# Attention over chosen tokens as masked 32x32 TensorE products with a joint softmax of eight heads

**Profiler page.** One profiled execution on the slowest core, in us unless ns is written; L12 is line 12 of the kernel. 1 busy time (PEld: TensorE's weight loads), 2 busy tenths in 40 slices (PEclk: granted clock), 3 DMA queues, 4 the chain that ended last, 5 costly groups with the idle time before them and its releaser, 6 DMA issues.

```text
span 976.7 us, 40447 instructions
## 1 busy us (share of the span) xinstructions
PE 841.5 (86%) x16787; PEld 700.8 (72%) x16818; DVE 706.3 (72%) x2172; ACT 627.8 (64%) x1289; POOL 73.0 (7%) x87
## 2 busy tenths in 40 slices
PE   6999669999999999999999898958667788888875
PEld 3444569999999999999998797824555555565653
DVE  2346457777777777777777587765979999999993
ACT  2545636666666666666665455338786788888885
POOL 0000000000000000000000000771000111111110
PEclk9999979999999999999999999969978999999997
DMA  9500000000000000000000022003000000000001
GB/s 331 204 1 0 3 1 4 4 2 0 0 0 0 0 0 0 0 0 0 0 1 4 3 113 95 1 1 130 1 1 2 2 23 21 21 11 21 21 22 33
DMA packets 10500, 26.34 MB, mean 27 GB/s; under 512 B 1088, under 2 KB 7488, under 8 KB 9280
## 3 DMA queue, kind: packets, MB, share of 16 engines
q1 hardware_dynamic: 10432, 25.38, 7.1%
HBM read 21.18 MB, written 4.19 MB: 26 GB/s over the span
## 4 chain that ended last, share of the span: by engine, by line
PE 35%; DVE 25%; ACT 15%; issue 10%; POOL 2%; DVEq 1%; DMA 1%; ACTq 1%; SPq 0%
PE bank L625 17%; PE bank L669 7%; PE bank L1697 3%; ACT area_x L1746 3%; PE bank L1178 2%; ACT area_s L1737 2%; DVE shi L820 2%; DVE h L817 2%; ACT area_s L707 2%; POOL h L1405 2%; ACT tc L714 2%; ACT area_x L1731 1%; DVE area_x L1815 1%; DVE area_x L845 1%; DVE res L862 1%
## 5 line engine op out<-in xcount | busy, mean ns | idle before, releaser
L625 PE MATMUL bank<-shi,area_h 128*128 128x64 f16 x4096 | 200.0, 194 | 8.7 <-DVE shi L820 8.7
L625 PE MATMUL bank<-area_x,area_w 128*128 (+1 forms) x6144 | 202.3, 194 | 4.7 <-issue 3.6
L625 PEld LDWEIGHTS bank<-shi,area_h 128*128 128x128 f16 x4096 | 189.8, 99 | 10.9 <-DVE shi L820 9.6
L625 PEld LDWEIGHTS bank<-area_x,area_w 128*128 128x128 f16 x6144 | 191.4, 98 | 6.1 <-issue 5.5
L707 ACT ACTIVATE area_s<-bank,tiny 128x256 f32<-128x256 f32 x256 | 107.0, 468 | 113.8 <-PE bank L625 112.5
L625 PE MATMUL bank<-slo,area_h 128*128 128x64 f16 x2048 | 138.9, 194 | 0.0
L625 PEld LDWEIGHTS bank<-slo,area_h 128*128 128x128 f16 x2048 | 126.7, 99 | 0.0
L669 PE MATMUL bank<-area_x,area_w 128*128 128x256 f16 x576 | 72.9, 277 | 19.7 <-DVE area_x L845 17.1
L817 DVE SCALAR_TENSOR_TENSOR h<-area_s,tc 128x128 f32 (+1 forms) x128 | 37.3, 291 | 59.2 <-ACT tc L714 59.2
L802 DVE SCALAR_TENSOR_TENSOR area_s<-area_s 128x128 f32<-128x128 f32 x128 | 36.8, 288 | 53.6 <-ACT area_s L707 53.6
L1645 PE MATMUL bank<-area_w,area_x 128*128 128x512 bf16 x225 | 59.9, 383 | 17.0 <-ACT area_x L1769 11.1
(11 more groups left out here) (260 smaller groups left out, 1687.3 us busy)
## 6 DMA issues: line engine op xcount, KB each, us to landing
h<-in_xt SPq DMA_DIRECT2D x8, 512.0 KB, 12.4
out_xt<-res SPq DMA_DIRECT2D x16, 256.0 KB, 2.5
area_w<-in_wqkv SPq DMA_DIRECT2D x1, 3072.0 KB, 11.2
area_x<-in_low SPq DMA_DIRECT2D x8, 256.0 KB, 11.8
h<-in_wh SPq DMA_DIRECT2D x2, 1024.0 KB, 14.5
h<-in_wx SPq DMA_DIRECT2D x2, 1024.0 KB, 15.7
area_s<-in_wsm SPq DMA_DIRECT2D x2, 768.0 KB, 8.1
area_h<-in_wo SPq DMA_DIRECT2D x1, 1024.0 KB, 11.3
```

Of the source, the lines that this page charges most:

```text
L625: mm = pe.matmul(gbank(l, s)[:, b * N:(b + 1) * N], w[:, k, b * P:(b + 1) * P], src(k), start=False, skip_group_check=True, stop=(last and ...
```

**Old kernel.**

| what | before |
|---|---|
| median of 3 runs | 975.27 us (974.43 to 975.43) |
| the profiled execution's own time | 978.51 us |
| its span in the trace | 976.7 us |
| mean granted TensorE clock | 0.966 of full |
| PE busy | 841.5 us (86%) |
| DVE busy | 706.3 us (72%) |
| ACT busy | 627.8 us (64%) |
| POOL busy | 73.0 us (7%) |

**Task.**

```python
def _forward(x, Wg, Wq, bq, Wkv, bkv, Wo, bo, ln_g, ln_b):
    cap = s_len // n_head                            # 64 // 16 = 4
    t = h = jnp.transpose(x, (1, 0, 2))              # 64 positions, 64 tokens, 256
    probs = jax.nn.softmax(h @ Wg, axis=-1)
    _, idx = jax.lax.top_k(jnp.transpose(probs, (0, 2, 1)), cap)
    idx = jnp.sort(idx, axis=-1)
    hg = jnp.transpose(jnp.take_along_axis(h[:, None, :, :], idx[..., None], axis=2), (1, 0, 2, 3))
    q = jnp.einsum('hbcd,hde->hbce', hg, Wq) + bq[:, None, None, :]
    kv = jnp.einsum('hbcd,hde->hbce', hg, Wkv) + bkv[:, None, None, :]
    k, v = jnp.split(kv, 2, axis=-1)                 # 64 features a head
    att = jnp.einsum('hbid,hbjd->hbij', q, k) * scale    # 4 x 4 for each position and head
    p = jax.nn.softmax(att, axis=1)                  # over the 64 positions
    av = jnp.einsum('hbij,hbjd->hbid', p, v)
    ao = jnp.einsum('hbid,hde->hbie', av, Wo) + bo
    outs = jnp.zeros_like(t).at[b_ids, tok].add(ao)  # back to the tokens
    y = t + outs                                     # then a layer norm
```

**Change tried.** The projection now has features on partitions for q and k (two heads of 64 features, 256 columns of position and token) and tokens on partitions for v. Scores come from TensorE: for each pair of heads, 32 consecutive columns (8 positions of 4 tokens) of k against the same 32 of q, so that 8 blocks of 4x4 on the diagonal are wanted and the others are masked by `own_time` and summed away by VectorE. The softmax is worked out for eight heads at a time (G is 0 or 1), on 32 partitions, and its weights are spread to masked 32x32 blocks, which TensorE multiplies by v. The value products' results are copied by ScalarE and VectorE in halves, and so are those of `wo`. GpSimd has no products of the attention any more; it adds the layer norm's bias to `res`, which ScalarE did. The order of the gathered columns changes from (token of four, head) to (head, token), written by the copy of the turned one-hot matrices. In each group G there are 64 score products and 64 value products.

```diff
-        bqkv = view(area_s, 4096, NH // 2, 3 * DH)
+        prep = view(area_s, 4096, NT, NH, CAP)
...
+            for m in range(4):
+                project(pe, m)
+            score_products(pe, 0)
+            project(pe, 4)
+            scores_turned(pe, 0)
+            project(pe, 5)
+            project(pe, 6)
+            weights_turned(pe, 0)
+            project(pe, 7)
+            score_products(pe, 1)
             pe.wait_ge(sg("ld_wo"), 16)
-...
-            pe.wait_ge(sg("ao"), KB * NP_)
+            weighted(pe, 0)
+            outputs(pe, 0)
+            scores_turned(pe, 1)
+            outputs(pe, 1)
+            outputs(pe, 2)
+            weights_turned(pe, 1)
+            outputs(pe, 3)
+            weighted(pe, 1)
+            for m in range(4, NP_):
+                outputs(pe, m)
+            pe.wait_ge(sg("ao_act"), NP_)
+            pe.wait_ge(sg("ao_dve"), NP_)
...
+        def chosen_tokens(k, h, at, n):
+            return hgt[:, k, h + NH * at:h + NH * (at + n):NH] if at + n < NT * P // NH else hgt[:, k, h + NH * at::NH]
+        def project(pe, m):
+            if m >= 4:
+                pe.wait_ge(sg("qk_dve" if m % 2 else "qk_act"), (m - 4) // 2 + 1)
+            for x in range(2):
+                for j in range(2):
+                    h = 2 * m + j
+                    for k in range(KB):
+                        mm = pe.matmul(bank[4 + m % 4][64 * j:64 * j + 64, 256 * x:256 * x + 256],
+                                       wqkv[:, h, k, DH * x:DH * x + DH], chosen_tokens(k, h, 0, 256),
+                                       start=(k == 0), stop=(k == KB - 1))
+            mm.then_inc(sg("qk_ps"), 1)
+            if m >= 4 and m % 2 == 0:
+                pe.wait_ge(sg("vt"), m // 2 - 1)
+            for hf in range(2):
+                for j in range(2):
+                    h = 2 * m + j
+                    for s in range(2):
+                        for k in range(KB):
+                            mm = pe.matmul(bank[2 + m // 2 % 2][64 * s:64 * s + 64,
+                                                               256 * (m % 2) + 128 * hf + 64 * j:][:, 0:DH],
+                                           chosen_tokens(k, h, 128 * hf + 64 * s, 64), wqkv[:, h, k, 2 * DH:3 * DH],
+                                           start=(k == 0), stop=(k == KB - 1))
+            if m % 2:
+                mm.then_inc(sg("v_ps"), 1)
+        def pair_block(G, hf, m, j):
+            return (2 * hf + j) * HG + m
+        def score_products(pe, G):
+            pe.wait_ge(sg("qk_act"), 2 * G + 2)
+            pe.wait_ge(sg("qk_dve"), 2 * G + 2)
+            if G:
+                pe.wait_ge(sg("pblk"), 1)
+            for hf in range(2):
+                for m in range(HG):
+                    for r in range(4):
+                        for j in range(2):
+                            e = slice(P * hf + 32 * r, P * hf + 32 * r + 32)
+                            at = 32 * (HG * hf + m)
+                            mm = pe.matmul(bank[j][32 * r:32 * r + 32, at:at + 32],
+                                           qk[64 * j:64 * j + 64, HG * G + m, 1, e], qk[64 * j:64 * j + 64, HG * G + m, 0, e],
+                                           start=True, stop=True)
+            mm.then_inc(sg("score_ps"), 1)
+        def scores_turned(pe, G):
+            pe.wait_ge(sg("att"), 4 * G + 4)
+            for hf in range(2):
+                mm = pe.transpose(bank[0][0:32, P * hf:P * hf + P],
+                                  att[G][:, 2 * HG * hf:2 * HG * (hf + 1)].rearrange("p a c -> p (a c)"), ident)
+            mm.then_inc(sg("att_t"), 1)
+        def weights_turned(pe, G):
+            pe.wait_ge(sg("pt"), 5 * G + 5)
+            for hf in range(2):
+                mm = pe.transpose(bank[1][:, 32 * hf:32 * hf + 32], pt[G][0:32, P * hf:P * hf + P], ident[0:32, 0:32])
+            mm.then_inc(sg("pt_t"), 1)
+        def weighted(pe, G):
+            if G == 0:
+                pe.wait_ge(sg("vt"), NP_ // 2)
+            pe.wait_ge(sg("pblk"), G + 1)
+            for hf in range(2):
+                for m in range(HG):
+                    for j in range(2):
+                        for r in range(4):
+                            e = slice(32 * r, 32 * r + 32)
+                            at = 256 * G + 32 * (2 * m + hf)
+                            mm = pe.matmul(bank[4 + r][64 * j:64 * j + 64, at:at + 32], vt[e, HG * G + m, hf, j, :],
+                                           pblk[G][e, pair_block(G, hf, m, j)].rearrange("p t c -> p (t c)"),
+                                           start=True, stop=True)
+            mm.then_inc(sg("av_ps"), 1)
+        def out_bank(m, j):
+            return bank[(2 if m < HG or m % 2 else 0) + j]
+        def outputs(pe, m):
+            if m % HG == 0:
+                pe.wait_ge(sg("avt_act"), 2 * (m // HG) + 2)
+                pe.wait_ge(sg("avt_dve"), 2 * (m // HG) + 2)
+            if m >= 1:
+                old = m - 1 if m <= HG else m - 2
+                pe.wait_ge(sg("ao_act"), old + 1)
+                pe.wait_ge(sg("ao_dve"), old + 1)
+            for k in range(KB):
+                for s in range(2):
+                    for j in range(2):
+                        mm = pe.matmul(out_bank(m, j)[64 * s:64 * s + 64, 256 * k:256 * k + 256],
+                                       wo[64 * j:64 * j + 64, m, k * P + 64 * s:k * P + 64 * s + 64],
+                                       avt[64 * j:64 * j + 64, m], start=True, stop=True)
+            mm.then_inc(sg("ao_ps"), 1)
...
-                act.copy(gbt[g % 4].rearrange("p s n -> p (s n)"), bank[g % 2][:, 0:2 * P])\
+                act.copy(gbt[g % 4].rearrange("p s (t c h) -> p (s t) h c", t=2, h=NH),
+                         bank[g % 2][:, 0:2 * P].rearrange("p (t h c) -> p t h c", h=NH, c=CAP))\
...
-            act.wait_ge(sg("x2_split"), NC)
-            for k in range(KB):
-                act.activation(res[:, k, :], res[:, k, :], ACT.Identity, bias=vec[:, LNB + k:LNB + k + 1])\
-                   .then_inc(sg("res_b"), 1)
-...
+            for m in (0, 2, 4):
+                projected(act, m)
+            expo_scores(act, 0)
+            projected(act, 6)
+            for r in range(2):
+                weighted_copy(act, 0, r)
+            ao_out(act, 0)
+            ao_out(act, 1)
+            expo_scores(act, 1)
+            ao_out(act, 2)
+            ao_out(act, 3)
+            for r in range(2):
+                weighted_copy(act, 1, r)
+            for m in range(HG, NP_):
+                ao_out(act, m)
...
+        def projected(act, m):
+            act.wait_ge(sg("qk_ps"), m + 1)
+            act.activation(qk[:, m, 0], bank[4 + m % 4][:, 0:256], ACT.Identity, bias=vec[:, BQ + m:BQ + m + 1])
+            act.activation(qk[:, m, 1], bank[4 + m % 4][:, 256:512], ACT.Identity, bias=vec[:, BK + m:BK + m + 1])\
+               .then_inc(sg("qk_act"), 1)
+        def projected_dve(dve, m):
+            dve.wait_ge(sg("qk_ps"), m + 1)
+            dve.tensor_scalar(qk[:, m, 0], bank[4 + m % 4][:, 0:256], vec[:, BQ + m:BQ + m + 1], None, ALU.add)
+            dve.tensor_scalar(qk[:, m, 1], bank[4 + m % 4][:, 256:512], vec[:, BK + m:BK + m + 1], None, ALU.add)\
+               .then_inc(sg("qk_dve"), 1)
+        def values(dve, a_):
+            if a_ == 0:
+                dve.wait_ge(sg("ld_bv"), 16)
+            dve.wait_ge(sg("v_ps"), a_ + 1)
+            dve.tensor_tensor(vt[:, 2 * a_:2 * a_ + 2], bank[2 + a_ % 2][:].rearrange("p (m f j d) -> p m f j d", m=2, f=2, j=2),
+                              bv[:, 2 * a_:2 * a_ + 2].unsqueeze(2).to_broadcast([P, 2, 2, 2, DH]), ALU.add)\
+               .then_inc(sg("vt"), 1)
+        def own_scores(dve, G):
+            dve.wait_ge(sg("score_ps"), G + 1)
+            blocks = [pblk[G].rearrange("p (f j m) t c -> p j f m t c", f=2, j=2)[:, j] for j in range(2)]
+            sums = [att[G].rearrange("p (f j m) c -> p j f m c", f=2, j=2)[:, j] for j in range(2)]
+            for j in range(2):
+                for hf in range(2):
+                    i = dve.tensor_tensor(blocks[j][:, hf],
+                                          bank[j][:, P * hf:P * hf + P].rearrange("p (m t c) -> p m t c", t=8, c=CAP),
+                                          own_time.unsqueeze(1).unsqueeze(3).to_broadcast([P, HG, 8, CAP]), ALU.mult)
+                i.then_inc(sg("att"), 1)
+            for j in range(2):
+                dve.wait_ge(sg("att"), 4 * G + 1 + j)
+                for hf in range(2):
+                    i = dve.tensor_reduce(sums[j][:, hf], blocks[j][:, hf].rearrange("p m t c -> p m c t"), AX, ALU.add)
+                i.then_inc(sg("att"), 1)
+        def shifted_scores(dve, G):
+            dve.wait_ge(sg("att_t"), G + 1)
+            o = bank[0][0:32, 0:256].rearrange("p (t c) -> p t c", c=CAP)
+            dve.tensor_reduce(amax[G], o.rearrange("p t c -> p c t"), AX, ALU.max).then_inc(sg("pt"), 1)
```

(181 more changed lines are left out.)

**Outcome.** The edit cost 4.2% of the run time.

The changed kernel takes 1016.31 us (1015.68 to 1018.43, 4 runs) against 975.35 us for the kernel before, measured beside it: a ratio of 1.042, with a 95% interval of 1.0405 to 1.0436. It is slower by 41 us, where 8 us of gain were forecast.

A forecast was written before the change was run, and what follows sets the result against it. The prediction took the attention stage, 60.4 us with everything behind it waiting, as the bound; its new terms summed to 50.5 us, about 10 less, and with part given back about 8 less: 967 us, between 958 and 975.

The forecast's parts named there:

- 8 us of gain: Whole kernel: about 10 us less in the attention stage, part given back, leaving about 8 us less, 967 us.
- The additions to the residual: GpSimd's long additions to the residual may hold up VectorE; 1 us allowed.
- the sign of it: In the kernel before, a two-column operation took 1325 ns beside GpSimd's memset; the ground for allowing 1 us.
- The projection: Attention's start: 64 products for q and k at about 110 ns, 128 for v at 43 ns, together 12.5 us.
- way to the other side: Attention's small products do not overlap: 130 ns or more each, 22 us more, about 985 us; slower by over 0.2%: 0.09.
- the 11 us of the forecast: Attention's 256 small score and value products at 43 ns each, the time of the 64-column products: 11 us.
- All of the attention that is not projection: Small products 11 us, softmax chains 12, first four outputs 8, last copies and four overlapped outputs 7.
- The load of the last weights: Before ScalarE's first quantization: load freed by the last value product, waited for about 2 us more than 1.28 us.
- 3 given back: Losses against the attention's gain: about 2 us more waiting for the weights' load, 1 us for GpSimd's additions.
- the first four groups of products with `wo`: Attention's first four outputs share one pair of banks, product and write in turn, about 2 us each, together 8.
- 12 us of softmax: Attention's two softmax chains, some ten dependent short steps each, partly beside projections and outputs; 12 us counted as open.

**Why the prediction was wrong.**

The change made the kernel slower by 41 us (1016.31 against 975.35), and two things in it caused most of that, both shown by runs that changed them alone: the layer norm's additions on GpSimd held VectorE (22.1 us), and the products for q and k read every sixteenth word of their moving operand (14.1 us). With both put right together the kernel took 981.42 us, 34.9 less; the 5.7 us that are then left were explained only in part.

**The additions to the residual were priced at 1 us and cost 22.** The change moves the layer norm's bias from ScalarE, where it ran beside the projection, to GpSimd, which begins as soon as the residual is complete, at 559 us. VectorE is then still at the last steps of the recurrence. One of its operations on 128x128 words took 8.89 us, another 8.91 and a third 0.96, where they take 0.29, 0.35 and 0.29: 17.8 us are lost in them. TensorE, left with 1.04 us of work between 569 and 579 us, had a granted clock of 0.52 between 570 and 590, so for the most part its lower level of 1.2 GHz, and a group of 96 products behind the wait took 4.52 us instead of 2.81. The first projection came at 633.79 us instead of 611.95. With the additions begun behind the first projection the kernel took 994.24 us, and the projection began at 611.57. With the additions where the change puts them, but in 32 pieces of 128x256, it took 996.81, and no VectorE operation that was held grew by more than 0.34 us. So VectorE is held for at most about one GpSimd instruction at a time, and the length of the instruction is the cost. The forecast had seen the sign of it in the kernel before, an operation on two columns that took 1325 ns beside a GpSimd memset, and priced one such wait; it didn't ask how long the new GpSimd instructions are (10.7 us) nor what VectorE does when they start.

The Trainium skill, SBUF — State Buffer, section "SBUF: two separate sides", says that GpSimd and VectorE share a pair of ports as an exclusive lock for the whole instruction, against VectorE operations in a two-port mode or with two SBUF inputs. (SBUF holds the operands here, PSUM TensorE's results.) The trace agrees on the block: the operations with two SBUF inputs were held for 8.9 us, and one that reads PSUM kept its 292 ns beside the small pieces. The hold is somewhat shorter than the GpSimd instruction as recorded: the first held operation ends at 568.34 us, and the first addition of 559.13 at about 569.8.

**The projection was put at 12.5 us and takes 43.3.** The change projects q and k with tokens as moving columns, and v with tokens as weights. In the chain of waits the eight groups of q and k take 28.9 us and those of v 14.4. Two errors lie in the term. First, the forecast divided the 21.23 us of the old projection by the trace's 256 instructions and took each for a product; the code has 128 products there, each of two instructions in float32. Counted so, the same rows of the kernel before give 14.2 us for the 64 products of q and k and 11.0 for the 128 of v, about 25 us in all, some 4 above the old projection, and no saving. Second, it took the rate of a moving operand with neighbouring columns. The new one takes every sixteenth float32 word, and each instruction of 256 columns took 235 ns. With neighbouring columns in its place (of other tokens, so that only the time counts), and nothing else changed, it took 125 ns and the kernel 1002.17 us, 14.1 less. The 3.4 us by which v exceeds its 11.0 were not taken apart by any run.

The Trainium skill, SBUF — State Buffer, section "Door 1: The DMA port swizzle", has SBUF in lines of 16 bytes, with a penalty for an access that goes to a new line. With steps of 64 bytes that would be every column, and the measured factor is 1.9. The measured step of sixteen words agrees with a penalty; that the lines are its reason is argued and not shown, as no run tried a step in between.

**What the forecast feared was not the cause.** Its way to the other side was that the 256 small score and value products would not overlap and cost 130 ns or more each, which it put at about 985 us (967 and 22 are 989). They were busy for 6.5 us in all, less than the 11 us of the forecast.

**What held.** GpSimd's products left the chain, and ScalarE's output writes were shared with VectorE: from the end of the last projection, at 678.89 us, to the last write, 29.0 us pass, where the old kernel needed 39.2 from its last projection at 633.18 to 672.4. So about 10 us were gained there, the way that was forecast, and the longer projection took them and more. All of the attention that is not projection was put at 38.0 us and took 30.8. The load of the last weights is waited for 4.13 us instead of 1.28, 2.9 more, where about 2 were forecast. The forecast's own terms (50.5 instead of 60.4, and 3 given back) come to 7 us of gain, not the 8 that it used.

**A smaller term that was mis-sized:** the first four groups of products with `wo` were put at 8 us and took 15.1 (684.77 to 699.90). VectorE has to serve the second softmax between their writes, so TensorE pauses up to 3.2 us before a group, and in this stretch, at a granted clock of 0.50, a group takes 1.98 us. The forecast had counted 12 us of softmax as a term of its own, so the two terms together were not too small; what was too small is the projection and the additions.

**What to carry to other kernels.**

Before work goes to GpSimd because it is idle, look at what VectorE does at the moment the work becomes ready, and at the length of one GpSimd instruction: a late start (994.24 us) or small pieces (996.81) removed most of a 22 us loss that the same amount of work caused in two long instructions (1016.31). A layout that makes TensorE's moving operand take one float32 word in sixteen made the products of q and k take 1.9 times as long here; so consider a gather into the order in which the products read, whose own cost no run here measured. And divide a group's time by the products in the code, not by the instructions in the trace.

**What the runs showed of the hardware.**

- A VectorE operation of 0.29 us became one of 8.89 us under a GpSimd instruction of 10.7, and it shows as busy time, not as a wait; between 540 and 730 us the chain of waits names VectorE, and GpSimd appears in it nowhere.
- Cutting GpSimd's two additions into 32 took the time lost in held VectorE operations from 17.8 us to about 3, and cost GpSimd itself 31.0 us instead of 21.4.
- 256 float32 products with 32 moving columns, on parts of the array of 64x32 and 32x64, are busy for 6.5 us, 25 ns each with both passes.
- The output product of a head pair took 1.98 us while the granted clock was 0.50 and TensorE paused between groups, and four of them in a row took 4.00 us from 702.97 on, with a clock of 1.00 between 702.9 and 707: a pause cost its own length and the slower group behind it.
